# Second expert bias added in the expert stages as a block of rows; joins on VectorE alone, no gate products on GpSimd

### What does this kernel compute?

```python
h1 = gelu(einsum('ecd,edh->ech', h, w1) + b1[:, None, :])      # graph layer, E = 64
h2 = einsum('ech,ehd->ecd', h1, w2) + b2[:, None, :]
y_s = where(valid, h2[slot], 0)
core = zeros((N, D)).at[tok_s].add(g_s[:, None] * y_s)         # g: the gate of each chosen expert
y = x + core; mean = y.mean(0); ...                            # batch norm follows

h = gelu(xf @ w1 + bb1); y = h @ w2 + bb2                      # dense layer, E = 8
acc = acc + we[:, None] * y
out = x + acc
```

### Which lines change?

The row b2[e] is loaded by a DMA that repeats it on all 128 partitions, behind w2 of the same block, and VectorE adds it as the result leaves PSUM. This DMA waits until VectorE has kept the result that used the same buffer last. Gate matrix, transposes, ScalarE copies, bias matmuls and GpSimd's joins go. VectorE adds gate times row directly to the home tile, and the column sums take each tile as it is done.

```diff
 # route
-                nc.vector.tensor_tensor(q.gates[:], q.gates[:], fits[:], ALU.mult).then_inc(s["gated"], 1)
+                then(nc.vector.tensor_tensor(q.gates[:], q.gates[:], fits[:], ALU.mult))
...
-                pool.wait_ge(s["gated"], 1)
-                nc.gpsimd.tensor_tensor(part[:], hot[0][:], pick(q.gates, 0), ALU.mult).then_inc(s["gates_spread"], 1)
-                nc.gpsimd.tensor_tensor(rank[:], hot[1][:], pick(q.gates, 1), ALU.mult).then_inc(s["gates_spread"], 1)
-                pool.wait_ge(s["gates_spread"], 2)
-                nc.gpsimd.tensor_tensor(q.logits[:], part[:], rank[:], ALU.add).then_inc(s["gates_spread"], 1)
 # run_experts
+        b2s = sb("b2s", [128, MU, D])
...
                     sp.dma_start(w2s[:, n], w2_rows[ds(e, 1)].rearrange("o p c h -> p (o c) h")).then_inc(w2_in[n], 16)
+                    if not isinstance(m, int):
+                        sp.wait_ge(s["y_kept"], m + (3 - MU + reuse))
+                    sp.dma_start(b2s[:, n], b2[ds(e, 1)].rearrange("o d -> (o d)").partition_broadcast(128)).then_inc(w2_in[n], 16)
...
-                    nc.vector.tensor_copy(y[:, v].rearrange("p w d -> p (w d)"), down_ps[v]).then_inc(s["y_kept"], 1)
+                    nc.vector.tensor_tensor(y[:, v], down_ps[v].rearrange("p (w d) -> p w d", w=W),
+                                            b2s[:, n].unsqueeze(1).broadcast_to([B, W, D]), ALU.add).then_inc(s["y_kept"], 1)
...
-                    copy_weights(m + 1, (u + 1) % MU, s["down_ready"], w2_in, w2s, 16 * i + 16)
+                    copy_weights(m + 1, (u + 1) % MU, s["down_ready"], w2_in, (w2s, b2s), 32 * i + 32)
 # combine
-                sp.dma_start(b2s[:], b2).then_inc(s["b2_in"], 16)
...
-                        sp.wait_ge(s["joined"], g + 1)
+                        sp.wait_ge(s["second"], U * (g + 1))
...
-                    nc.gpsimd.tensor_tensor(home[:, at, :], home[:, at, :], total[:, at, :], ALU.add).then_inc(s["joined"], 1)
...
-                        dve.wait_ge(s["bias_ready"], i + 1)
-                        nc.vector.scalar_tensor_tensor(total[:, i, :], y[:, i, 0:D], q.gates[:, i, 0:1], bias[u],
+                        nc.vector.scalar_tensor_tensor(home[:, i, :], y[:, i, 0:D], q.gates[:, i, 0:1], home[:, i, :],
...
-                        nc.vector.scalar_tensor_tensor(total[:, i, :], y[:, i, D:2 * D], q.gates[:, i, 1:2], total[:, i, :],
+                        nc.vector.scalar_tensor_tensor(home[:, i, :], y[:, i, D:2 * D], q.gates[:, i, 1:2], home[:, i, :],
...
-                        nc.scalar.activation(gatesT[:, u, :], turned[u], ACT.Copy).then_inc(s["gatesT_kept"], 1)
...
-                        nc.tensor.transpose(turned[u], q.logits[:, U * g + u, :], r.ident[0:T, 0:T]).then_inc(s["gates_turned"], 1)
...
-                        nc.tensor.matmul(bias[u], gatesT[:, u, :], b2s[:], start=True, stop=True).then_inc(s["bias_ready"], 1)
...
-                    pe.wait_ge(s["joined"], g + 1)
-                    for u in range(U):
-                        nc.tensor.matmul(sums, r.ones[:], r.nodes[:, U * g + u, :], start=False, stop=False)
...
+                    for i in range(NT):
+                        pe.wait_ge(s["second"], i + 1)
+                        done = nc.tensor.matmul(sums, r.ones[:], r.nodes[:, i, :], start=i == 0, stop=i == NT - 1)
```

More of the change, by code:

```diff
@@ L1096, in route @@
 def route(nc, name, r, q, experts, cap, dense):
-    names = "passed step act_step pe_step top_found id_found chosen marked placed halves_ready halves_free gated gates_spread counted hi_ready rows_ready rows_kept"
+    names = "passed step act_step pe_step top_found id_found chosen marked placed halves_ready halves_free counted hi_ready rows_ready rows_kept"
     cut = CUTS[experts]
@@ L1254, in _ @@
                                allow_small_or_imprecise_dtypes=True).then_inc(s["counted"], 1)
-                pool.wait_ge(s["gated"], 1)
-                nc.gpsimd.tensor_tensor(part[:], hot[0][:], pick(q.gates, 0), ALU.mult).then_inc(s["gates_spread"], 1)
-                nc.gpsimd.tensor_tensor(rank[:], hot[1][:], pick(q.gates, 1), ALU.mult).then_inc(s["gates_spread"], 1)
-                pool.wait_ge(s["gates_spread"], 2)
-                nc.gpsimd.tensor_tensor(q.logits[:], part[:], rank[:], ALU.add).then_inc(s["gates_spread"], 1)
-                pool.wait_ge(s["gates_spread"], 3)
+                pool.wait_ge(s["counted"], 1)
             @block.scalar
@@ L1302, in _, with run_experts @@
                 nc.tensor.matmul(table, r.zeros[0:T, 0:B], r.zeros[0:T, 0:2 * blocks], start=False, stop=True).then_inc(s["pe_step"], 1)
-def run_experts(nc, name, r, q, experts, w1, w2, b1):
+def run_experts(nc, name, r, q, experts, w1, w2, b1, b2):
     cut = CUTS[experts]
@@ L1356, in _ @@
                 n = loop_steps(sp)
-                for w in (w1_in, w2_in):
+                for w, each in ((w1_in, 16), (w2_in, 32)):
                     for u in range(MU):
-                        sp.wait_ge(w[u], 16 * n + (16 if u == 0 else 0))
+                        sp.wait_ge(w[u], each * n + (each if u == 0 else 0))
                 sp.sem_inc(s["passed"], 1)
@@ L1409, in stage_x, with keep_y @@
                     nc.vector.tensor_copy(x_idx[:, W * n:W * n + W], q.token_of[:, ds(W * m, W)]).then_inc(s["x_idx"], 1)
-                def keep_y(m, v, uses):
+                def keep_y(m, v, n, uses):
                     if uses is not None:
@@ L1415, in keep_y, with copy_weights @@
                     dve.wait_ge(s["down_ready"], m + 1 + MU)
-                    nc.vector.tensor_copy(y[:, v].rearrange("p w d -> p (w d)"), down_ps[v]).then_inc(s["y_kept"], 1)
-                def copy_weights(m, n, ready, w_in, ws, landed):
+                    nc.vector.tensor_tensor(y[:, v], down_ps[v].rearrange("p (w d) -> p w d", w=W),
+                                            b2s[:, n].unsqueeze(1).broadcast_to([B, W, D]), ALU.add).then_inc(s["y_kept"], 1)
+                def copy_weights(m, n, ready, w_in, parts, landed):
                     if reuse:
@@ L1423, in copy_weights @@
                             dve.wait_ge(w_in[(n - 1) % MU], landed)
-                            nc.vector.tensor_copy(ws[:, n], ws[:, (n - 1) % MU]).then_inc(w_in[n], 16)
+                            for ws in parts:
+                                nc.vector.tensor_copy(ws[:, n], ws[:, (n - 1) % MU]).then_inc(w_in[n], 16)
                 for m in range(MU):
@@ L1429, in _ @@
                     stage_x(m + MU, m)
-                copy_weights(1, 1, s["up_ready"], w1_in, w1s, 16)
+                copy_weights(1, 1, s["up_ready"], w1_in, (w1s,), 16)
                 def step(i, u):
@@ L1434, in step @@
                     stage_x(m + 2 + MU, (u + 2) % MU)
-                    copy_weights(m + 2, (u + 2) % MU, s["up_ready"], w1_in, w1s, 16 * i + 16 * (1 + (u + 1) // MU))
-                    copy_weights(m + 1, (u + 1) % MU, s["down_ready"], w2_in, w2s, 16 * i + 16)
-                    keep_y(m, u % 2, None if u < 2 and isinstance(i, int) else MU // 2 * i + u // 2)
+                    copy_weights(m + 2, (u + 2) % MU, s["up_ready"], w1_in, (w1s,), 16 * i + 16 * (1 + (u + 1) // MU))
+                    copy_weights(m + 1, (u + 1) % MU, s["down_ready"], w2_in, (w2s, b2s), 32 * i + 32)
+                    keep_y(m, u % 2, u, None if u < 2 and isinstance(i, int) else MU // 2 * i + u // 2)
                 for u in range(MU):
@@ L1506, in _, with combine @@
                         up(MU * i + u + 1, (u + 1) % 2, (u + 1) % MU, 16 * i + 16 * (1 + (u + 1) // MU))
[L1507 to L1514, removed]
+                        down(MU * i + u, u % 2, u, 32 * i + 32)
+def combine(nc, name, r, q, out):
+    names = "first second summed meaned out_stored" + "".join(f" y_in{g}" for g in range(NG))
     with phase(nc, name, names) as k:
@@ L1517, in combine @@
         y_in = [s[f"y_in{g}"] for g in range(NG)]
-        b2s = sb("b2", [E, D])
         y = sb("y", [T, NT, 2 * D])
[L1520 to L1523, removed]
         sums = k.banks[7][0:T, 0:D]
@@ L1539, in _ @@
                     sp.wait_ge(s["out_stored"], 32 * NG)
[L1540 to L1546, removed]
-                    nc.gpsimd.tensor_tensor(home[:, at, :], home[:, at, :], total[:, at, :], ALU.add).then_inc(s["joined"], 1)
-                pool.wait_ge(s["joined"], NG)
             @block.vector
@@ L1561, in _ @@
                         dve.wait_ge(s["first"], i + 1)
-                        nc.vector.scalar_tensor_tensor(total[:, i, :], y[:, i, D:2 * D], q.gates[:, i, 1:2], total[:, i, :],
+                        nc.vector.scalar_tensor_tensor(home[:, i, :], y[:, i, D:2 * D], q.gates[:, i, 1:2], home[:, i, :],
                                                        ALU.mult, ALU.add).then_inc(s["second"], 1)
+                dve.wait_ge(s["second"], NT)
                 if out is None:
@@ L1567, in _ @@
                     dve.wait_ge(s["meaned"], 1)
[L1569 to L1574, removed]
```

(23 more changed lines are left out.)

### What did one profiled run look like?

How to read it: one execution, slowest core, us unless ns; L and a number is a source line. 1 busy time by engine, 2 the same in 40 slices (tenths; PEclk the granted TensorE clock), 3 DMA queues, 4 the chain that set the end, 5 groups by cost and what they waited for, 6 DMA issues and landing times. The chain is left out here.

```text
span 1580.7 us, 25577 instructions
## 1 busy us (share of the span) xinstructions
PE 1262.0 (80%) x7477; PEld 1059.6 (67%) x7477; DVE 602.9 (38%) x1653; ACT 312.4 (20%) x830; POOL 750.4 (47%) x729
## 2 busy tenths in 40 slices
PE   3858875887969697888159999999966736999977
PEld 3735654575848577678039999999845625888864
DVE  5662455332231413224753332333435871121115
ACT  1520100202111020202023232232213121212211
POOL 2026364677776767630315555555521013555543
PEclk9978755998979798895559999999968557999995
DMA  6065123233333333212037889887670204666659
GB/s 130 1 199 168 42 79 111 86 104 97 94 97 92 102 87 104 87 57 72 11 103 233 259 274 324 258 271 242 198 162 9 65 16 153 213 207 214 213 151 238
DMA packets 141654, 222.20 MB, mean 141 GB/s; under 512 B 18441, under 2 KB 90531, under 8 KB 141592
## 3 DMA queue, kind: packets, MB, share of 16 engines
q1 hardware_dynamic: 107627, 136.82, 28.2%
q0 software_dynamic: 32880, 84.30, 18.1%
q10 hardware_dynamic: 1084, 0.28, 0.1%
HBM read 189.32 MB, written 37.55 MB: 144 GB/s over the span
## 5 line engine op out<-in xcount | busy, mean ns | idle before, releaser
L666 POOL DMA_INDIRECT graph_rows<-scaled_nodes,src_idx x391 | 394.4, 1009 | 284.7 <-issue 115.0
L972 PE MATMUL graph_psum<-graph_hot,graph_rows 128*128 128x128 f32 x1568 | 203.5, 297 | 49.9 <-DVE graph_hot L729 49.9
L972 PEld LDWEIGHTS graph_psum<-graph_hot,graph_rows 128*128 128x128 f32 x1568 | 200.3, 213 | 55.5 <-issue 55.4
L1487 PE MATMUL graph_experts_psum<-graph_experts_xT,graph_experts_w1s 128*128 128x128 f32 x1360 | 168.5, 278 | 2.3 <-DMA graph_experts_w1s<-in_gnn_w 1.6
L1487 PEld LDWEIGHTS graph_experts_psum<-graph_experts_xT,graph_experts_w1s 128*128 128x128 f32 x1360 | 160.5, 194 | 4.2 <-DVE graph_experts_xT L1405 2.3
L1497 PE MATMUL graph_experts_psum<-graph_experts_w2s,graph_experts_hidden 128*128 128x256 f32 x672 | 159.1, 380 | 0.4 <-ACT graph_experts_hidden L1455 0.4
L1379 POOL DMA_INDIRECT graph_pairs<-graph_experts_y,graph_experts_y_idx x84 | 86.1, 1026 | 123.1 <-DVE graph_experts_x_idx L1409 87.1
L1455 ACT ACTIVATE graph_experts_hidden<-graph_experts_psum,graph_experts_b1T 128x128 f32<-128x128 f32 x340 | 96.9, 368 | 220.3 <-PE graph_experts_psum L1487 219.6
L737 DVE TENSOR_TENSOR accT<-accT,graph_psum 128x256 f32 x49 | 20.7, 422 | 301.6 <-PE graph_psum L972 298.3
L1497 PEld LDWEIGHTS graph_experts_psum<-graph_experts_w2s,graph_experts_hidden 128*128 128x128 f32 x672 | 121.4, 191 | 13.4 <-issue 0.5
L1371 POOL DMA_INDIRECT graph_experts_x<-graph_tokens,graph_experts_x_idx x90 | 90.8, 1009 | 58.2 <-DVE graph_experts_x_idx L1409 32.0
(11 more groups left out here) (461 smaller groups left out, 1596.9 us busy)
## 6 DMA issues: line engine op xcount, KB each, us to landing
graph_experts_w1s<-in_gnn_w SPq DMA_DIRECT2D x64, 512.0 KB, 4.6
graph_experts_w2s<-in_gnn_w SPq DMA_DIRECT2D x64, 512.0 KB, 4.8
dense_experts_w1s<-in_ffn_W SPq DMA_DIRECT2D x29, 512.0 KB
dense_experts_w2s<-in_ffn_W SPq DMA_DIRECT2D x29, 512.0 KB, 3.9
graph_rows<-scaled_nodes,src_idx POOLq DMA_INDIRECT x391, 2.7
graph_pairs<-graph_blank SPq DMA_DIRECT2D x1, 5600.0 KB
graph_combine_y<-graph_pairs SPq DMA_DIRECT2D x5, 1120.0 KB
dense_combine_y<-dense_pairs SPq DMA_DIRECT2D x5, 1120.0 KB
```

The costliest lines, as they stand in the source:

```text
L666: nc.gpsimd.indirect_dma_start(out=rows[:, GC * n + c, :], out_offset=None, in_=a.h_dram[:, :], in_offset=bass.IndirectOffsetOnAxis(ap=a.s ...
L972: done = nc.tensor.matmul(seg[n][:, c * W:(c + 1) * W], rows[:, GC * (g % RING) + e, c * 128:(c + 1) * 128], hot[n][:, e, :], start=e == 0 ...
L1487: done = nc.tensor.matmul(up_ps[v][:, j * W * B:(j + 1) * W * B], w1s[:, n, c, j * 128:(j + 1) * 128], xT[:, v, c, :], start=c == 0, stop= ...
```

### What were the times without the change?

| what | before |
|---|---|
| time, median of 3 runs | 1588.15 us (1586.93 to 1588.24) |
| profiled execution's own time | 1582.43 us |
| its span | 1580.7 us |
| busy: PE / PEld / DVE / ACT / POOL | 80 / 67 / 38 / 20 / 47% of the span |
| graph experts, w1 and w2 | 64 DMAs each, 512 KB each, 4.6 and 4.8 us to landing |
| dense experts, w1 and w2 | 29 DMAs each, 512 KB each |
| combine, rows of `pairs` | 5 large DMAs of 1120 KB in each layer |
| HBM over the span | 144 GB/s |

### Did it help?

The kernel now needs 0.6% less time.

The changed kernel takes 1577.88 us (median of 4 runs, 1574.81 to 1581.37) against 1587.54 us before: a ratio of 0.994 with a 95% interval of 0.9918 to 0.9961, about 9.7 us less. The profiled execution took 1574.81 us, with a span of 1573.0 us, 7.7 us under the span of before. The profiled execution of the kernel before was a quick one, 1582.43 us where its median is 1587.54, so differences between the two traces are good to some microseconds only.

A forecast was written before the change was run, and what follows sets the result against it. It took VectorE's chain to bound the graph route, bias and join waits the graph combine, row landing the dense combine, TensorE with DMA close the graph experts; 7.7 + 1 + 8 + 3 - 3 = 17 us off 1588: 1571 us (1562 to 1584).

The forecast's parts named there:

- Graph route: VectorE's chain in the graph route: three operations no longer overlap GpSimd's gate products, so 7.7 us leave the path.
- Dense route: Dense layer's route: its products are an eighth as wide as the graph route's, so about 1 us more is won.
- Graph combine: End of graph layer: two bias waits gone (3 us), GpSimd's join (3), trailing sums (2), 8 us won.
- Dense combine: End of dense layer: paced by its rows' landing until the last group, so only the last join goes, 3 us.
- Dense experts: Expert blocks of the dense layer: at 0.6 of DMA they should hide their added transfers.
- Graph experts: Expert blocks of the graph layer: added bias transfers and later first weight, mostly hidden, cost 3 us.
- four buffers hide most of it: In the graph experts, four buffers should hide most of the added transfer and later first weight, leaving 3 us.
- The transfer that was feared most: Graph experts: 0.13 MB more per fetch, 25 us in all; if all shows, near 1593 us; chance of slower 0.08.

### Why was the prediction right in direction and too large in size?

The prediction was 1571 us (1562 to 1584); the kernel took 1577.9. The range held it, but the gain was 9.7 us where 17 were forecast.

The main cause of the measured outcome: taking GpSimd's products and joins and the bias matmuls off the path won about 20 us, and the later issue of the next first weight by SyncE in the graph experts took 10 to 11 us back. With the bias DMA and its wait taken out of the graph experts the kernel took 1566.5 us, against 1586.1 before on the same chip; with only the wait and a DMA of a single row put back, it took 1577.2 us. SyncE waited for the kept result in that kernel only once, for 0.3 us, so what delays w1 is the issue of one more DMA, and not that wait.

- **Graph route, 7.7 us forecast, 8.2 measured.** Three VectorE operations that had taken 2.88, 2.81 and 3.49 us beside GpSimd's products took 0.19, 0.19 and 0.51 us without them. Right. The Trainium skill, page "SBUF — State Buffer", section "Who interferes with whom", says that VectorE and GpSimd share a pair of SBUF ports, which whoever issues first holds for the whole instruction, and that a VectorE instruction that needs the pair and comes second blocks fully meanwhile. The trace agrees: in the kernel before, GpSimd's first product started at 781.99 us and took 2.88 us, and the VectorE operation on 50 columns that started 0.05 us after it took 2.88 us too.
- **Dense route, about 1 us forecast, 0.4 measured.** Too small to matter either way.
- **Graph combine, 8 us forecast, 8.1 measured.** Right: waits for the bias matmul, the last join and the trailing sums went, and the landing of the rows of `pairs` paces the stage.
- **Dense combine, 3 us forecast, 3.7 measured.** Right: the last store follows VectorE directly; 2.88 us of it are the last join, and 0.56 us are two waits for the bias matmuls in the last group, which the forecast left out.
- **Dense experts, hidden by forecast, 0.8 us longer in the profiled execution.** Near enough.
- **Graph experts, 3 us forecast, 10 to 11 measured (13.7 in the profiled execution). This is the step that failed.** The prediction named both candidates, 0.4 us of added transfer for each fetch (25 us in all) and a first weight that is issued about 1 us later, and then said that four buffers hide most of it. The second was the one that showed, and it was mis-sized. The w1 of a block was issued 2.0 us behind the w2 of the block before, because SyncE loads two registers in between; the bias DMA made that at least 2.57 us, a delay of 0.56 us and not of 1 us. What was mis-sized is how much of it four buffers hide. TensorE was 99.7% busy there, so it had no idle time in which to take up a late weight: its wait for w1 rose from 1.6 us to 9.5 us in all, spread over 11 places. The execution traced without the bias DMA had 6.8 us of this wait, and the one with a single row 11.8 us, so the size of the loss rests on the repeated times and not on these sums. Four buffers decide how early a load may start by its semaphores, not when a serial issuer gets to it: SyncE waited 61 times for a buffer of w2, and only 3 times for one of w1, which then left as soon as SyncE came to it.
- **The transfer that was feared most was nearly harmless in its place.** With one row for each expert instead of 128 the time did not move (1577.2 against 1577.9 us). In the changed kernel the DMA share rose to 0.92 only, not to 0.95. With all rows sent but one register load of SyncE saved, the smallest gap fell back to 2.05 us and the time to 1570.5 us. Between that kernel and the one without the DMA stays a rest of some 4 us by the medians; the two further operations in each route account for some 1.2 us of it in the traces, and whether the packets cost the other 3 us stays open.

The Trainium skill, page "DMA: Bandwidth & Descriptors", section "Latency and other measured facts", gives about 0.6 us as the least that a tensor load costs. The trace differs, and it decides: SyncE's own tensor loads in this stage of the changed kernel, which are its register loads, took 0.27 us each in the median, and one load less, with the code around it, took 0.52 us from SyncE's smallest gap (2.57 to 2.05 us).

### What carries over to other kernels?

Before adding a DMA to a queue that prefetches for a full engine, list what its issuer does between the last issue and the next critical one (register loads, waits, issues) and add the new one's time to it: here 0.56 us for each of 64 fetches cost 10 to 11 us. A DMA that isn't urgent should be issued so that the urgent one doesn't come later, and doesn't travel beside it either. An issuer's register loads can be thinned: one table with two facts in it gave back about 7 us.

### What did the runs show of the hardware that was not expected?

Some 8 MB of bias rows cost at most some 4 us when they were issued on w1's own queue 1.5 us or more ahead of it, and 23 us (1566.5 to 1589.2 us) when ScalarE's queue sent them about when w1 set off, mostly 0.6 us behind it: the median way of w1 was then 6.3 us, against 5.1 us and, without the rows, 4.6 us.

A short wait of TensorE could cost more than its own length. In the changed kernel it waited 2.08 us for a w1 that landed at 1131.75 us, and the matmuls behind the wait ran at half the rate; the windows view around it (columns as above):

```profile
1120.00:1129.00 9.00, 8.73 (x57) 7.68 (x56) 1.94 (x8) 3.09 (x12) 4.93 (x5) 1.00 0.99 299
1129.00:1132.00 3.00, 0.92 (x6) 0.58 (x5) 0.88 (x4) 0.00 (x0) 0.66 (x1) 0.96 0.96 343
1132.00:1135.40 3.40, 3.40 (x17) 3.40 (x18) 0.15 (x1) 0.00 (x0) 1.32 (x2) 0.54 1.01 349
1135.40:1140.00 4.60, 4.60 (x32) 4.24 (x31) 1.61 (x5) 1.79 (x7) 1.21 (x2) 1.00 0.13 48
```

The granted clock was 0.54 in the 3.4 us behind the wait, close to the lower of its two levels (1.2 GHz of 2.4), and 1.00 again after them; the 16 matmuls took 3.67 us where they take 2.05 us behind shorter waits. Waits of up to 1.76 us elsewhere in this stage were followed by 2.05 us. The length of the wait alone does not decide it. With a single row for each expert, a wait of 2.46 us was followed by matmuls of 2.05 us at a granted clock of 1.00. With 128 different rows in place of one row repeated, waits of 2.63 and 2.10 us were followed by a clock of 0.63 and 0.61 over the next 4.4 us, and one of 2.08 us by 1.00. What decides between them is not shown.
